# Denominators of a head group set ahead of its values on TensorE, in a two-layer cross attention kernel

**Trace summary.** One profiled execution on the slowest core, in us unless ns is written; L12 is line 12 of the kernel. 1 busy time (PEld: TensorE's weight loads), 2 busy tenths in 40 slices (PEclk: granted clock), 3 DMA queues, 4 the chain that ended last, 5 costly groups with the idle time before them and its releaser, 6 DMA issues.

```text
span 1490.2 us, 26003 instructions
## 1 busy us (share of the span) xinstructions
PE 1413.7 (95%) x8048; PEld 569.7 (38%) x8048; DVE 1023.8 (69%) x1961; ACT 655.9 (44%) x1301; POOL 302.7 (20%) x303
## 2 busy tenths in 40 slices
PE   5789899999999999999999999999999999998988
PEld 4332334343443434343443434343443434342333
DVE  6835476776868676776868676776868676775644
ACT  4433443526354544526354544525354544525322
POOL 5002121212222121212222121212222121210201
PEclk9999899999999999999999999999999999999999
DMA  9860405041240505041240505041230505031000
GB/s 304 164 179 1 128 12 156 13 127 44 84 105 14 155 11 155 11 129 42 89 100 15 154 11 155 11 130 40 94 95 16 152 11 155 11 70 40 8 32 29
DMA packets 95106, 121.22 MB, mean 81 GB/s; under 512 B 18528, under 2 KB 55904, under 8 KB 95072
## 3 DMA queue, kind: packets, MB, share of 16 engines
q1 hardware_dynamic: 91056, 117.78, 28.2%
q10 hardware_dynamic: 4016, 3.01, 0.6%
HBM read 66.67 MB, written 22.22 MB: 60 GB/s over the span
## 4 chain that ended last, share of the span: by engine, by line
PE 75%; DVE 11%; issue 6%; ACT 5%; DMA 1%; SPq 1%; ACTq 1%; DVEq 0%; POOL 0%
PE pair L1447 43%; PE pair L1545 5%; PE pair L1601 4%; PE pair L1585 3%; PE pair L1589 3%; PE pair L1571 3%; PE pair L1641 2%; DVE XH L1152 2%; PE pair L1676 2%; PE pair L1680 2%; DVE mx L1050 2%; PE pair L1460 2%; ACT Pr L757 1%; PE pair L1660 1%; PE pair L1620 1%
## 5 line engine op out<-in xcount | busy, mean ns | idle before, releaser
L1447 PE MATMUL pair<-XH,W 128*128 128x512 f16 x1536 | 360.0, 379 | 2.2 <-DVE XH L1152 1.6
L1050 DVE TENSOR_REDUCE mx<-pair 128x2 f32<-128x308 f32 x512 | 226.9, 470 | 108.6 <-PE pair L1545 107.8
L1447 PEld LDWEIGHTS pair<-XH,W 128*128 128x128 f16 x1536 | 148.6, 98 | 161.4 <-DVE XH L1158 3.7
L1447 PE MATMUL pair<-AT,WQ 128*128 128x512 f16 x768 | 192.8, 379 | 0.4 <-DVE mx L1050 0.4
L1447 PE MATMUL pair<-WO,AO 128*128 128x512 f16 x768 | 187.4, 382 | 3.4 <-POOL AO L631 3.4
L749 ACT ACTIVATE Pr<-pair 128x512 f32<-128x512 f32 x256 | 143.4, 604 | 67.2 <-PE pair L1571 65.7
L631 POOL TENSOR_TENSOR AO<-ybuf,AO 128x512 f16<-128x512 f32 x64 | 87.0, 1370 | 336.1 <-ACT AO L763 336.1
L1115 DVE TENSOR_REDUCE mx<-pair 128x2 f32<-128x308 f32 x256 | 116.0, 476 | 51.7 <-PE pair L1641 50.8
L1545 PE MATMUL pair<-img,Qs 128*128 128x308 f16 x512 | 126.7, 298 | 8.1 <-DVE mx L1050 5.8
L635 POOL TENSOR_TENSOR ry<-msy,mhalf 128x1 f32<-128x1 f32 x64 | 42.5, 672 | 416.9 <-DVE msy L1091 416.9
L796 ACT ACTIVATE Pr<-pair 128x512 f32<-128x512 f32 x160 | 88.6, 595 | 74.6 <-PE pair L1665 66.6
(11 more groups left out here) (173 smaller groups left out, 1970.5 us busy)
## 6 DMA issues: line engine op xcount, KB each, us to landing
Qst<-Qs SPq DMA_DIRECT2D x192, 128.0 KB, 9.8
xin<-x SPq DMA_DIRECT2D x16, 1024.0 KB, 8.1
xt_in<-xt SPq DMA_DIRECT2D x16, 1024.0 KB, 10.6
xres<-x SPq DMA_DIRECT2D x16, 1024.0 KB, 5.5
out<-outb SPq DMA_DIRECT2D x64, 256.0 KB, 2.0
Q1st<-Q1s SPq DMA_DIRECT2D x192, 32.0 KB, 1.8
img<-stacks_d SPq DMA_DIRECT2D x12, 154.0 KB, 9.9
values_d<-Pr ACTq DMA_DIRECT2D x1, 1344.0 KB, 5.5
```

The lines of the kernel that those rows point to most:

```text
L1050: dve.tensor_reduce(mx[:, s, 4 * m + 2 * half:4 * m + 2 * half + 2], ring_f[bank_f(f"m{n}")][:, 0:UNIT].rearrange("p (h k) -> p h k", h=2) ...
L1447: ins = pe.matmul(dst, lhs(p, c), rhs(q, c), start=c == 0 and n == 0, stop=c == chunks - 1 and n == len(PASSES) - 1)
```

**Starting point.**

| what | value |
|---|---|
| time, median of 3 | 1495.37 us (1492.28 to 1496.1) |
| profiled execution: time, span | 1491.92 us, 1490.2 us |
| PE busy over the span | 1413.7 us, 95% |
| DVE, ACT, POOL busy | 1023.8 us (69%), 655.9 us (44%), 302.7 us (20%) |
| TensorE clock granted, mean | 0.989 of full |
| chain that ended last | PE 75%, DVE 11%, issue 6%, ACT 5% |
| one step of the loop, 758 to 843 us | PE busy 83.47 of 85.00 us, DVE 61.36, ACT 39.06, POOL 17.86, granted clock 1.00 |

**Reference program.**

```python
# layer 0
Q = (rmsnorm(x, g_q) @ Wq) by heads;  K, V = (rmsnorm(ctx, g_c) @ Wk, Wv) by heads
out = softmax(Q @ K.T * 32 ** -0.5) @ V
x = rmsnorm(x + out @ Wo, g_out)
# layer 1
out = softmax((x @ W_q) @ (ctx @ W_k).T / 4) @ (ctx @ W_v)      # by heads
X = x + out @ W_o
x = relu(X @ w1.T + b1) @ w2.T + b2 + X
```

**Patch.**

`denominators` of a group now comes before `values` of the same group, and the waits for the exponentials of the group and for the values image moved from `values` into `denominators`. The orders of units of all five engines were written anew to go with it; nothing is computed otherwise. In the new PE order other units stand between the two: `x2_transpose`, `x_spread` and `x2_transpose` in group 0, one `max_unit1` in group 1, and longer stretches in groups 2 and 3. Besides, `values(a, 3)` now stands directly ahead of the first `scores1`, where `denominators(a, 3)` stood, and `query(f, 3)` stands ahead of `project_out(a, 2)`.

```diff
@@ -91,8 +91,8 @@
     names = nums("r{}", 4) + nums("s0{}", 4)
     for g in range(G0 - 1):
         n = g + 1
-        names += [f"s{n}0", f"s{n}1", f"w{g}", f"s{n}2", f"s{n}3", f"v{g}"]
-    return names + [f"w{G0 - 1}", f"v{G0 - 1}"]
+        names += [f"s{n}0", f"s{n}1", f"v{g}", f"w{g}", f"s{n}2", f"s{n}3"]
+    return names + [f"v{G0 - 1}", f"w{G0 - 1}"]
 
 
 
@@ -640,13 +647,10 @@
                 pool.tensor_tensor(XT[:, m, :], XT[:, m, :], b2_c[:, m:m + 1].to_broadcast([P, T]), ALU.add).then_inc(pool_b, 1)
 
             def step(f, a, b_):
-                if b_ is not None:
-                    for n in range(2):
-                        norm_y(b_, n)
                 if f is not None:
                     norm_x(f)
                 if b_ is not None:
-                    for n in range(2, 4):
+                    for n in range(4):
                         norm_y(b_, n)
                 if f is not None:
                     for n in range(4):
@@ -825,30 +829,25 @@
                     for n in range(2):
                         x2_evac(b_, n)
                 if a is not None:
-                    for n in range(3):
-                        exps(a, 1, n)
+                    exps(a, 1, 0)
                 if b_ is not None:
                     for n in range(2, 4):
                         x2_evac(b_, n)
                 if a is not None:
-                    exps(a, 1, 3)
-                if f is not None:
-                    for n in range(2):
+                    for n in range(1, 4):
+                        exps(a, 1, n)
+                    exps(a, 2, 0)
+                if b_ is not None:
+                    q1_hi(b_)
...
@@ -1167,17 +1166,14 @@
 
             def step(f, a, b_):
                 if b_ is not None:
-                    for n in range(2):
-                        mean_y(b_, n)
+                    mean_y(b_, 0)
                 if f is not None:
                     mean_x(f)
                 if b_ is not None:
+                    mean_y(b_, 1)
                     norm_y(b_, 0)
                     mean_y(b_, 2)
                     norm_y(b_, 1)
-                if f is not None:
-                    x_normed(f, 0)
-                if b_ is not None:
                     x2_lo(b_, 0)
                     mean_y(b_, 3)
                     norm_y(b_, 2)
@@ -1185,129 +1181,115 @@
                     norm_y(b_, 3)
                     for n in range(2, 4):
                         x2_lo(b_, n)
-                if f is not None:
-                    x_normed(f, 1)
                 if a is not None:
                     o_evac(a, 0)
                 if f is not None:
-                    for n in range(2, 4):
+                    for n in range(4):
                         x_normed(f, n)
...
@@ -1577,9 +1559,6 @@
                     pe.wait_ge(dve_a, DVE_A.upto(a, f"o{g - 1}"))
                 elif not early(a):
                     pe.wait_ge(dve_b, DVE_B.upto(a - 2, "od1"))
-                if g == 0:
-                    pe.wait_ge(values0_in, N_VALUES0 * batch_of(a) + N_VALUES0)
-                pe.wait_ge(act_a, ACT_A.upto(a, f"e{g}3"))
                 for j in range(4):
                     h = 4 * g + j
                     pe.matmul(bank_o[32 * j:32 * j + 32, :], V0[:, h * D0:(h + 1) * D0], Pr[:, 4 * (g % 2) + j, :],
@@ -1591,6 +1570,9 @@
                 ins.then_inc(pe_a, 1)
 
             def denominators(a, g):
+                if g == 0:
+                    pe.wait_ge(values0_in, N_VALUES0 * batch_of(a) + N_VALUES0)
+                pe.wait_ge(act_a, ACT_A.upto(a, f"e{g}3"))
                 if g == 0:
                     if not static_first(a):
                         pe.wait_ge(dve_a, DVE_A.upto(a - 1, "dt"))
@@ -1711,116 +1693,116 @@
                 if a is not None:
                     for n in range(4):
                         scores_rest(a, n)
+                    for n in range(4):
+                        scores(a, 0, n)
+                if b_ is not None:
+                    x2_transpose(b_, 0)
+                if a is not None:
                     for n in range(2):
-                        scores(a, 0, n)
-                if b_ is not None:
-                    x2_transpose(b_, 0)
-                if a is not None:
+                        scores(a, 1, n)
+                if b_ is not None:
+                    x2_transpose(b_, 1)
+                if a is not None:
+                    denominators(a, 0)
+                if b_ is not None:
+                    x2_transpose(b_, 2)
+                if f is not None:
+                    x_spread(f)
+                if b_ is not None:
+                    x2_transpose(b_, 3)
+                if a is not None:
+                    values(a, 0)
                     for n in range(2, 4):
-                        scores(a, 0, n)
-                if f is not None:
-                    x_spread(f)
-                if a is not None:
-                    scores(a, 1, 0)
-                if b_ is not None:
-                    x2_transpose(b_, 1)
-                if a is not None:
-                    scores(a, 1, 1)
-                    values(a, 0)
-                    scores(a, 1, 2)
-                if b_ is not None:
-                    x2_transpose(b_, 2)
-                if a is not None:
-                    scores(a, 1, 3)
-                if b_ is not None:
-                    x2_transpose(b_, 3)
-                if a is not None:
-                    denominators(a, 0)
+                        scores(a, 1, n)
+                if b_ is not None:
+                    for n in range(2):
+                        query1(b_, n)
+                if a is not None:
                     for n in range(2):
                         scores(a, 2, n)
                 if b_ is not None:
-                    for n in range(4):
+                    for n in range(2, 4):
                         query1(b_, n)
                 if a is not None:
+                    denominators(a, 1)
+                if b_ is not None:
+                    max_unit1(b_, 0)
+                if a is not None:
                     values(a, 1)
                 if b_ is not None:
+                    for n in range(1, 3):
...
+                    for n in range(7, 9):
+                        max_unit1(b_, n)
+                if a is not None:
+                    denominators(a, 2)
+                if b_ is not None:
+                    for n in range(9, 11):
+                        max_unit1(b_, n)
...
-                        max_unit1(b_, n)
+                    max_unit1(b_, 15)
                 if a is not None:
                     values(a, 2)
-                if b_ is not None:
-                    max_unit1(b_, 15)
+                if f is not None:
+                    max_unit(f, 1)
                 if a is not None:
                     scores(a, 3, 2)
                 if f is not None:
-                    for n in range(1, 3):
-                        max_unit(f, n)
+                    max_unit(f, 2)
                 if a is not None:
                     scores(a, 3, 3)
-                    denominators(a, 2)
                 if b_ is not None:
                     max_transpose1(b_)
                 if f is not None:
                     for n in range(3, 5):
                         max_unit(f, n)
                 if a is not None:
-                    values(a, 3)
+                    denominators(a, 3)
                 if f is not None:
                     for n in range(5, 7):
                         max_unit(f, n)
                 if a is not None:
-                    denominators(a, 3)
+                    values(a, 3)
                 if b_ is not None:
                     scores1(b_, 0, 4)
                     scores1(b_, 0, 0)
...
                 if f is not None:
-                    max_unit(f, 12)
+                    for n in range(13, 15):
+                        max_unit(f, n)
                 if a is not None:
                     for n in range(1, 4):
                         project_out(a, 1, n)
-                    for n in range(3):
-                        project_out(a, 2, n)
-                if b_ is not None:
-                    for n in range(2):
-                        project_out1(b_, n)
-                if f is not None:
-                    for n in range(13, 15):
-                        max_unit(f, n)
-                if a is not None:
-                    project_out(a, 2, 3)
-                    project_out(a, 3, 0)
-                if b_ is not None:
-                    project_out1(b_, 2)
-                if a is not None:
-                    project_out(a, 3, 1)
-                if b_ is not None:
-                    project_out1(b_, 3)
-                if a is not None:
-                    for n in range(2, 4):
-                        project_out(a, 3, n)
                 if f is not None:
                     max_unit(f, 15)
                     for n in range(4):
```

(108 more changed lines are left out.)

123 lines of the change are left out of this document (49 added, 74 removed).

**After the run.** Slower: a run takes 2.6% more time than it did.

The changed kernel takes 1532.24 us (median of 4, 1529.94 to 1535.2) against 1493.86 us: ratio 1.0255, 95% interval 1.0241 to 1.0269. It is 38.4 us slower.

A forecast was written before the change was run, and what follows sets the result against it. The prediction took TensorE, busy 83.47 of 85 us at full clock, as the bound. Its terms, 0.14 + 0.4 - 0.35, gave about +0.2 us per step, +2.7 us over 14 steps: 1497 us predicted, range 1484 to 1508 us.

The forecast's parts named there:

- only two things can move the time: Whole loop, bounded by TensorE at full clock: only its own stream's cost and stalls at the head of a step count.
- the 1.5 us of idle time per step: Head of a step: stalls of about 1.5 us per step, of which new orders might remove 0.9 us.
- The head, estimated at +0.3 to +0.5 us per step: Head of a step: TensorE waits for banks during eight exponentials; moving x_spread later removes 0.46 us of filling.
- The change of form: Layer 1 rest scores: now behind 32-row values instead of denominators, 0.36 us instead of 0.22, so +0.14 us per step.
- No saving from joining, as other units stand between: Denominators and values, all four groups: joining would save 0.13 us and one change back per group; none counted.
- The wait of the maximum units, -0.35 us per step: Maximum units' wait for VectorE, 5.8 us in all, should go because the last query comes earlier.
- its strongest other side: Head of a step: new orders also close most stalls, giving 1483 us; chance of a faster kernel 0.33.

**Why the prediction was wrong.**

**The main cause.** The changed kernel is 38.4 us slower (ratio 1.0255), and the largest part that a run shows is TensorE's clock. It falls to half at the head of 12 of the 14 full steps: 53.5 us at 1.2 GHz behind the first 190 us, against 3.3 us before. With the new order PE works on 20 matmuls in the first 4 us of a step instead of 25 and pauses more often while ScalarE empties the score banks; the clock falls behind that. The proof is a pair of kernels. The changed kernel with only the row of negated maxima sent ahead of two output stores took 1526.4 us. The same kernel with seven matmuls more per step in those pauses, and nothing else altered, kept the full clock in every step that got them and took 1512.1 us, with more work. That puts 14 us at least of the 38.4 on the clock. At most it is about 28 us, an estimate: half of the 57 us more at half clock (the head of the first full step, 10.2 against 3.4 us, counted in), as if all work in them ran at half speed. The row sent first gives 5.9 us, and with the row first and the pauses filled 18 us are still left (1512.1 against 1493.9), so the clock is not the whole of it. The Trainium skill, "TensorE: Matmul & The Clock Gate", section "A second HAM failure mode: psum-queue depth-cycling", tells of a kernel in which short idle pauses of TensorE between groups of matmuls, as PSUM banks are cycled, let the clock swing between half and full. The trace agrees: the granted clock was 1.00 where the pauses were filled and 0.63 over 4 us where they were not.

**The step that failed: "only two things can move the time".** The prediction took the price of TensorE's own stream and the stalls at the head, and held the full clock for given because the profile before showed it. It put the clock at nothing and read the 1.5 us of idle time per step as a reserve. But the clock moved by itself: a stall at the head cost its own length and, in most steps, a slow stretch behind it. In the changed kernel the two steps without a slow stretch took 84.5 and 84.2 us; the other twelve took 85.0 to 88.0, waits for the row included.

**The row that arrives late: not seen.** The prediction weighed no transfer. The next step's scores need the row of negated maxima in Qst, and PE waited 9.8 us for it in 11 steps, which also adds idle time just ahead of the head. The new SyncE order sends two output stores ahead of the row, and the new VectorE order makes those outputs late. The row sent first gave 5.9 us back, the head in the old order 10.0 us, both together 22.9 us (1509.3 us). That is more than the sum: with the row first the head alone still had 55.0 us at half clock, with the head as before the late row still had 23.9 us, with both there were 9.0 us. In the kernel before, the same order of row and stores cost nothing (1494.7 us, ratio 0.9994 to 1.0025), so the row is late only together with the other new orders. Nor do the stores explain the whole delay: the row took 4.1 us to land in the changed kernel and still 4.0 us with the stores behind it, against 2.1 us in the kernel before with or without them ahead.

**The head, estimated at +0.3 to +0.5 us per step: right at full clock.** From the first rest unit to the transpose of the layer 1 maxima PE took 29.5 us before, 30.0 us in both changed steps at full clock, and 30.9 to 32.8 in the others. The size was right for the idle time, though the prediction named only `x_spread` as the filling that goes. The first `x2_transpose` went too, behind two more score units, and the second pair of those units now waits 0.20 us for ScalarE:

```profile
786.09 1.10 PE L1553 MATMUL pair<-Qst,img 97*128 97x512 f16 x2 [0.20 <-ACT Pr L753]
```

The term left out what the idle time sets off. At full clock a whole step took 84.2 and 84.5 us against 83.7, so 0.5 to 0.8 us more, where the prediction had summed up 0.2.

**The change of form: right.** The prediction said that the rest scores of layer 1 would lose their cheap place behind denominators, at +0.14 us. In the changed kernel they start 0.99 us behind the second four matmuls of `values`:

```profile
814.26 0.42 PE L1527 MATMUL pair<-img,Qs 128*128 128x308 f16 x2
814.81 1.06 PE L1583 MATMUL pair<-Pr,img 128*32 128x512 f32 x8
...
817.17 1.06 PE L1568 MATMUL pair<-Pr,img 32*32 32x512 f32 x8
818.16 0.40 PE L1647 MATMUL pair<-Q1st,img 98*32 98x512 f16 x4
```

Behind denominators it was 0.88 us in the kernel before, so +0.11:

```profile
707.78 1.07 PE L1601 MATMUL pair<-Pr,img 128*32 128x512 f32 x8
708.66 0.40 PE L1665 MATMUL pair<-Q1st,img 98*32 98x512 f16 x4
```

The lines of the changed kernel show 0.2 us more that nobody forecast: denominators of the last group start 0.55 us behind the two maximum units ahead of them, where `values` started 0.35 us behind (705.07 to 705.42). The stretch from the layer 1 transpose to its first `values` grew from 8.1 to 8.4 us.

**"No saving from joining, as other units stand between": right.** When the pairs were really joined, `values` started 0.86 us behind denominators; where one maximum unit of 0.13 us stands between them, it starts 1.24 us behind. The Trainium skill, "TensorEngine Tiling (Array Packing)", section "Key Properties", states that changing the tiling mode drains the engine; the trace agrees so far as a change of form costs 0.13 us, 0.86 against 0.99 us for the same four strips. The joined kernel was still slower by far, 1582.7 us: by its trace the next transposes came 1.8 us later, ScalarE copied them out ahead of the next exponentials, and TensorE waited 30.8 us for those.

**The wait of the maximum units, -0.35 us per step: right.** It went from 5.8 to 1.3 us in all, and the stretch from the first `values` of layer 1 to the maxima transpose fell from 40.4 to 40.0 us.

**What is left.** With the row first and the head as before, 16 us remain. About 6 are the 0.4 us per full step: the change of form and the order around it cost 0.3 us, the last `x2_transpose` waits 0.60 us for VectorE instead of 0.16, and the maxima give 0.4 us back. Some 5 are the first step: the new VectorE order does the residuals of y later, SyncE waits for them before it loads x again (152.21 us before, 159.06 changed) and only then sends the queries into Qst, for which PE waits 4.9 us. The changes of batch, where a step takes up to 0.9 us more, and 9.0 us of half clock make up the rest; no run parts these.

**What to read in the profile before.** The forecast called 1483 us its strongest other side, on the idea that new orders close stalls, and set the upper end of its range at 1508 us. The rival that came true, that units taken out of the idle time of the head cost the clock of what follows, was not weighed, though the clock line of the profile before shows a slice at 0.8 in the start-up, from 149 to 186 us, where PE is busy for 8 tenths.

**What to carry to other kernels.**

When a tuned order is changed, look first at the place where TensorE is least busy: units that stand there can be worth more than their own time, because the idle time they cover can cost the clock of what follows, as it did here. Then follow every transfer that the next step starts with through the DMA queue, and ask which engine makes ready what now stands ahead of it. And a saving on one engine (0.13 us for a change of form) is real only if what the others deliver still comes in time; the kernel with denominators and values really joined took 73 us more than the one it was made from.

**What the hardware showed.**

- The clock fell without any long stop: with the row of maxima sent first, most heads have no idle stretch of PE above 0.5 us, and the slow stretch follows all the same, in 13 of 14 full steps. Two steps of the changed kernel with the same pauses kept the full clock.
- At half clock PE reads as fully busy, 4.00 of 4.00 us, so the share of busy time hides it: it was 94% after and 95% before. The count of matmuls in the window (23 against 32) and the mean of one group (four transposes 1.06 us, not 0.66) show it.
- Adding matmuls in the pauses made the kernel faster, by 14.3 us for seven per step.
- Two output stores of 256 KB ahead of a small row in the queue did not lengthen its landing in the kernel before: 2.1 us (median) with them and without.
- Four f32 strip matmuls cost 0.86 us behind the same form and 0.99 us behind another.
